# Output layers computed feature-major in pairs of row blocks, and one scheme of double pairs for all layers with 4096 inputs

### What is the reference?

```python
xn = layernorm(x)                                  # 8192 tokens x 2048
# branch A: 2048 -> 2 x 4096 -> 4096 -> 2048
xz = einsum('bsh,ih->bsi', xn, W_in)
a, z = split(xz, 2)                                # each 4096 wide
a = einsum('bsk,ik->bsi', a, conv_w)               # 4096 x 4096
A = einsum('bsi,hi->bsh', (a * D) * silu(z), W_out)
# branch B: 2048 -> 4096 -> 4096 -> 2048
h = relu(einsum('bpd,hd->bph', xn, W1) + b1)
h = relu(einsum('bpd,hd->bph', h, W2) + b2)        # 4096 x 4096
B = einsum('bpd,od->bpo', h, W3) + b3
out = x + A + B                                    # W_x, W_dt, b_dt do not reach the output
```

### What does the change do?

Layers 3 to 6 all go by one program now. The output layers have the weights as the stationary operand and 512 tokens as the moving one, as layers 3 and 4 had, so OUT is kept as features x tokens and turned by the host; the residual comes in as XT, and b3 is a column of constants. Layers 3 to 6 go by two row pairs at a time (g0, g1), with the next pairs named n0, n1 (N = q + 1). Weights come as single 512 KB blocks, and each weight sum overwrites one of its operands. `nested` can split products in these layers too, but `DEEP` is empty, so none is split there. The helper of the inner products (layers 0 to 2) waits for the weight sums after its first four matmuls. In the last step of a layer both pairs' products 6 and 7 end before the new layer's 5, 5, 2, 2, 3, 3, 4 begin.

Weight sums, combinations, and the last outputs (VectorE):

```diff
+            def sum_5(g):
+                w_loaded(g, 0)
+                w_loaded(g, 1)
+                e.tensor_tensor(blk(g, 1), blk(g, 0), blk(g, 1), ALU.add).then_inc(s_w[5], 1)
+            def sum_2(g):
+                w_loaded(g, 2)
+                w_loaded(g, 3)
+                e.tensor_tensor(blk(g, 2), blk(g, 2), blk(g, 3), ALU.add).then_inc(s_w[2], 1)
+            def sum_1(g):
+                e.wait_ge(s_m[3], done(g))
+                e.wait_ge(s_w[5], done(g))
+                e.tensor_tensor(blk(g, 0), blk(g, 0), blk(g, 3), ALU.add).then_inc(s_w[1], 1)
...
+            def sum_6(g):
+                used(2, g // 2)
+                e.wait_ge(s_w[1], done(g))
+                e.tensor_tensor(blk(g, 2), blk(g, 2), blk(g, 0), ALU.subtract).then_inc(s_w[6], 1)
+            def sum_7(g):
+                used(5, g // 2)
+                e.wait_ge(s_w[1], done(g))
+                e.tensor_tensor(blk(g, 1), blk(g, 1), blk(g, 0), ALU.subtract).then_inc(s_w[7], 1)
...
             def make_d(g):
                 e.wait_ge(s_s2, done(g))
-                whole(g, 5)
-                e.tensor_tensor(e_buf(g % 2), ps[banks(g)[0]][:], e_buf(g % 2), ALU.add).then_inc(s_d, 1)
+                m = 5 if g < G16 else 2
...
+            def close_out(g, b, src):
+                if g == L:
+                    e.wait_ge(s_resadd, 2)
+                    t = e.tensor_tensor(tile(g, b), src, tile(g, b), ALU.add)
+                else:
+                    tile_free(g, b)
+                    if layer(g) == 6:
+                        t = e.scalar_tensor_tensor(tile(g, b), src, b3_at(g, b), e_buf(g % 2), ALU.add, ALU.add)
+                    else:
+                        t = e.tensor_tensor(tile(g, b), src, e_buf(g % 2), ALU.add)
+                t.then_inc({"22": s_c22, "11": s_c11}[b], 1)
```

Products (TensorE):

```diff
+            def weights(q, m, i):
+                e.wait_ge(s_ws[m], 4 * nth(m, q) - (4 - i if q > Q1 else 0))
...
             def inner_a(q, m):
-                e.wait_ge(s_ws[m], 4 * nth(q))
-                if q == Q0:
-                    e.wait_ge(s_xt[m], 4)
+                e.wait_ge(s_w[m], done(2 * q + 1))
                 inner(q, m, 1, SCRATCH[m], 0, start=True)
+                weights(q, m, 1)
+                tokens(q, m, 1)
                 inner(q, m, 5, SCRATCH[m], 256).then_inc(s_ia[m], 1)
...
             def product_3(g):
-                e.wait_ge(s_d, done(g))
+                e.wait_ge(s_d if g < G16 else s_s2, done(g))
                 product(g, 3, banks(g)[0])
 
             def product_4(g):
-                e.wait_ge(s_s2, done(g))
+                e.wait_ge(s_s2 if g < G16 else s_d, done(g))
                 product(g, 4, banks(g)[1])
+            def product_5(g):
+                e.wait_ge(s_c22, done(g - 2))
+                product(g, 5, banks(g)[0])
+            def product_2(g):
+                e.wait_ge(s_c11, done(g - 2))
+                product(g, 2, banks(g)[1])
...
-                a, b, c = banks(g)
-                switch = g % NPAIR == 0
-                e.wait_ge(s_c22, done(g - 2))
-                product(g, 5, a)
-                e.wait_ge(s_c11, done(g - 2))
-                e.wait_ge(s_s2, done(g - 2))
-                product(g, 2, b)
-                if switch:
-                    product_6(g - 1)
-                    product_7(g - 1)
-                e.wait_ge(s_e, done(g - 2))
-                product(g, 1, c)
-                if not switch:
-                    product_6(g - 1)
-                    product_7(g - 1)
-                product_3(g)
-                product_4(g)
-            def o_product(x, m):
...
-                    for tp in (2 * u, 2 * u + 1):
-                        lo = (tp % 2) * CW
-                        for k in range(16):
-                            if tp == 0 and first and m in s_f and k % 4 == 0:
-                                e.wait_ge(s_f[m], fbase(m, s) + k // 4 + 1)
-                            if tp == 0 and m in s_ow and k % 8 == 0:
-                                e.wait_ge(s_ow[m], 2 * x + k // 8 + 1)
-                            mm = e.matmul(ps[OB[m][u]][:, lo:lo + CW],
-                                          f[:, k * TH + tp * 128:k * TH + (tp + 1) * 128],
-                                          w[:, k * CW:(k + 1) * CW],
-                                          start=(m in (5, 2, 1) and k == 0 and tp % 2 == 0), stop=(k == 15),
-                                          skip_group_check=True)
-                    mm.then_inc(s_om[m], 1)
...
+                    product_6(g1)
+                    product_7(g1)
+            def first_pairs(q):
+                g0, g1 = 2 * q, 2 * q + 1
+                product_5(g0)
+                product_5(g1)
+                product_2(g0)
+                product_2(g1)
+                product_3(g0)
+                product_3(g1)
+                product_4(g0)
+            first_pairs(G16 // 2)
+            for q in range(G16 // 2, QL + 1):
+                g0, g1, N = 2 * q, 2 * q + 1, q + 1
+                last = N in QFIRST or N > QL
...
+                else:
+                    product_1(g0)
+                    product_4(g1)
+                    product_1(g1)
+                    product_6(g0)
+                    if last:
+                        product_6(g1)
+                    product_7(g0)
+                if last:
+                    product_7(g1)
+                    if N <= QL:
+                        first_pairs(N)
...
+                else:
+                    product_5(2 * N)
+                    product_6(g1)
+                    product_7(g1)
+                    product_2(2 * N)
+                    product_5(2 * N + 1)
+                    product_3(2 * N)
+                    product_2(2 * N + 1)
+                    product_3(2 * N + 1)
+                    product_4(2 * N)
```

The sums at a change of layer (VectorE):

```diff
+            def form_3(s):
+                blocks(s, "12")
+                if s == 3:
+                    e.wait_ge(s_m[4], done(G16 - 1))
+                else:
+                    e.wait_ge(s_m[6], done(BASE[s] - 1))
+                pieces(s, 3, 4)
...
+            def first_sums(q):
+                s = layer(2 * q)
+                form_4(s)
+                make_d(2 * q)
+                form_1(s)
+                make_d(2 * q + 1)
+                sum_1(2 * q)
+                gate_12(2 * q)
+                sum_1(2 * q + 1)
+                gate_12(2 * q + 1)
...
+                elif N in QFIRST or N > QL:
+                    if x1:
+                        for i in (2, 3, 4):
+                            inner_sum(q, 1, i)
+                    sum_6(g0)
+                    gate_21(g0)
+                    sum_6(g1)
+                    if x1:
+                        inner_12(q, 1)
+                    sum_7(g0)
+                    gate_21(g1)
+                    sum_7(g1)
+                    if x1:
+                        inner_22(q, 1)
+                    make_e(g0)
+                    close6(g0)
+                    if N <= QL:
+                        sum_5(n0)
+                    make_e(g1)
+                    if N > QL:
+                        add_rest("22")
+                        add_rest("11")
+                    close6(g1)
+                    if N <= QL:
+                        sum_5(n1)
+                        form_3(s + 1)
+                    close7(g0)
+                    close7(g1)
+                    if N <= QL:
+                        sum_2(n0)
+                        sum_2(n1)
+                        first_sums(N)
```

Loads (SyncE) and stores (GpSimd), with the places in OUT:

```diff
+            q = G16 // 2
+            for i0, gs in ((0, (2 * q, 2 * q + 1)), (2, (2 * q, 2 * q + 1)), (0, (2 * q + 2, 2 * q + 3))):
+                for g in gs:
+                    for i in (i0, i0 + 1):
+                        e.wait_ge(s_m[7], done(G16 - 6 + WSLOT[(g, i)] // 2))
+                        load_block(g, i)
+            for q in range(G16 // 2, QL + 1):
+                g0, g1, N, M = 2 * q, 2 * q + 1, q + 1, q + 2
+                x1 = nested(1, q)
+                xn = N <= QL and nested(5, N)
+                if N <= QL:
+                    e.wait_ge(s_m[4], done(g0))
+                    e.wait_ge(s_w[1], done(g0))
+                    load_block(2 * N, 2)
...
+                if N <= QL:
+                    e.wait_ge(s_m[4], done(g1))
+                    e.wait_ge(s_w[1], done(g1))
+                    load_block(2 * N, 3)
...
+                if N <= QL:
+                    e.wait_ge(s_m[6], done(g0))
+                    load_block(2 * N + 1, 2)
...
+                if N <= QL:
+                    e.wait_ge(s_m[7], done(g0))
+                    load_block(2 * N + 1, 3)
...
+                if M <= QL:
+                    e.wait_ge(s_m[6], done(g1))
+                    load_block(2 * M, 0)
...
+                if M <= QL:
+                    e.wait_ge(s_m[7], done(g1))
+                    load_block(2 * M, 1)
+                    load_block(2 * M + 1, 0)
```

(311 more changed lines are left out.)

862 lines of the change are left out of this document (368 added, 494 removed).

### Where does the old version spend its time?

The page is one execution under the profiler, slowest core; times in us unless marked ns, Lnnn a source line. Parts: engine busy times, 40 slices in busy tenths (PEclk is TensorE's granted clock), DMA queues, the critical chain, the costliest instruction groups (busy, mean ns, idle before and its releaser), DMA issues.

```text
span 1770.9 us, 29419 instructions; the slowest of 8 cores (1766.6 to 1770.9 us)
## 1 busy us (share of the span) xinstructions
PE 1737.3 (98%) x10792; PEld 1053.0 (59%) x10792; DVE 1027.0 (58%) x1505; ACT 298.6 (17%) x571; POOL 151.1 (9%) x176
## 2 busy tenths in 40 slices
PE   5899999999999999999999999999999999999999
PEld 3456666666666544444444444444444888888888
DVE  6777777787777874444454743333334733356443
ACT  4222233333343200000000011111111100000000
POOL 0000000000000100000000000000000111112221
PEclk9999999999999999999999999999999999999999
DMA  9445544455455723443336633223336766997653
GB/s 283 131 159 167 160 152 156 165 167 167 137 178 177 259 75 140 143 143 136 106 116 215 237 119 119 88 91 119 119 119 217 223 134 135 210 265 138 116 106 56
DMA packets 64684, 272.00 MB, mean 154 GB/s; under 512 B 6560, under 2 KB 24480, under 8 KB 49056
## 3 DMA queue, kind: packets, MB, share of 16 engines
q1 hardware_dynamic: 31552, 169.88, 29.6%
q0 software_dynamic: 32448, 91.76, 19.4%
q10 hardware_dynamic: 544, 8.47, 1.9%
HBM read 211.37 MB, written 67.11 MB: 157 GB/s over the span
## 4 chain that ended last, share of the span: by engine, by line
PE 95%; DMA 2%; DVE 2%; issue 1%; SPq 0%; ACT 0%; DVEq 0%; ACTq 0%
PE ps L591 61%; PE ps L763 22%; PE ps L628 11%; DMA sW<-X 2%; PE ps L566 1%; DVE sF L817 0%; DVE sW L836 0%; SPq L338 0%; SPq L343 0%; DVE sST L784 0%; DVE sF L859 0%; DVE sF L856 0%; DVE sW L848 0%; DVE sW L845 0%; DVE sW L850 0%
## 5 line engine op out<-in xcount | busy, mean ns | idle before, releaser
L591 PE MATMUL ps<-sF,sW 128*128 128x512 bf16 (+1 forms) x5104 | 1131.9, 380 | 0.7 <-DVE sM L887 0.4
L591 PEld LDWEIGHTS ps<-sF,sW 128*128 128x128 f16 x5104 | 499.1, 98 | 566.8 <-issue 3.6
L836 DVE TENSOR_TENSOR sW<-sW 128x1024 f16<-128x1024 f16 (+1 forms) x390 | 341.5, 905 | 152.0 <-DMA sW<-W 113.9
L763 PE MATMUL ps<-sW,sF 128*128 128x256 f16 x3584 | 391.6, 273 | 0.0
L763 PEld LDWEIGHTS ps<-sW,sF 128*128 128x128 bf16 x3584 | 350.5, 98 | 41.2
L628 PE MATMUL ps<-sF,sW 128*128 128x256 f16 x1848 | 231.5, 273 | 5.8 <-DVE sW L850 5.8
L628 PEld LDWEIGHTS ps<-sF,sW 128*128 128x128 f16 x1848 | 180.8, 98 | 65.4 <-issue 7.5
L1316 ACT ACTIVATE sM<-ps 128x512 f32<-128x512 f32 x78 | 46.5, 596 | 490.8 <-PE ps L591 473.4
L887 DVE TENSOR_TENSOR sM<-ps,sM 128x512 f32<-128x512 f32 x78 | 53.8, 689 | 122.9 <-ACT sM L1316 122.9
L817 DVE TENSOR_TENSOR sF<-sF 128x2048 bf16<-128x2048 bf16 (+1 forms) x86 | 99.4, 1222 | 3.0 <-DMA sF<-H2S 2.0
L526 POOL DMA_DIRECT2D OUT<-sM x62 | 74.1, 1223 | 294.1 <-DVE sM L1164 122.8
(11 more groups left out here) (59 smaller groups left out, 559.8 us busy)
## 6 DMA issues: line engine op xcount, KB each, us to landing
sW<-W SPq DMA_DIRECT2D x48, 1024.0 KB, 9.7
sW<-WC SPq DMA_DIRECT2D x32, 1024.0 KB, 8.0
sW<-WX SPq DMA_DIRECT2D x32, 512.0 KB, 5.7
sW<-WZ SPq DMA_DIRECT2D x32, 512.0 KB, 4.9
sW<-W SPq DMA_DIRECT2D x32, 512.0 KB, 4.9
sW<-WO SPq DMA_DIRECT2D x16, 1024.0 KB, 8.2
OUT<-sM POOLq DMA_DIRECT2D x62, 256.0 KB, 5.5
ZS<-sM POOLq DMA_DIRECT2D x16, 512.0 KB, 5.1
```

Source lines behind the costliest of these rows:

```text
L591: mm = e.matmul(ps[bank][:], w[:, k * 128:(k + 1) * 128], x[:, k * TH:(k + 1) * TH], start=(m in (5, 2, 1) and k == 0), stop=(k == nk - 1) ...
L763: mm = e.matmul(ps[OB[m][u]][:, lo:lo + CW], f[:, k * TH + tp * 128:k * TH + (tp + 1) * 128], w[:, k * CW:(k + 1) * CW], start=(m in (5, 2 ...
L836: e.tensor_tensor(w_at(g, m), raw(g, a), raw(g, b), op).then_inc(s_w[m], 1)
```

### How long did it take before?

| what | us |
|---|---|
| time, median of 3 | 1770.6 |
| time of the profiled execution | 1772.44 |
| its span, slowest core (fastest core) | 1770.9 (1766.6) |
| TensorE busy | 1737.3 |
| VectorE busy | 1027.0 |
| ScalarE busy | 298.6 |
| GpSimd busy | 151.1 |
| matmuls of the output layers (3584 of 256 columns) | 391.6 |
| matmuls of layers 3 and 4 (3584 of 512 columns) | 774.7 |

### Faster or slower?

The edit cost 0.53% of the run time.

The kernel after took 1781.0 us (median of 5 executions: 1779.4, 1780.3, 1781.0, 1998.1 and 2008.4 us) against 1770.8 us for the kernel before, measured again beside it: a ratio of 1.0053, with a 95% interval of 1.0033 to 1.0073. It is slower by about 0.5%. Some executions of several kernels here took 1845 us and more whatever the kernel; medians count them, ratios leave them out.

The account below looks back on a forecast made before the run. The prediction took TensorE to bound the kernel wherever the change acts. From 1770.6 us it took 4.4 for matmul pace and 1.3 for the inner products, and added 1 for new gaps: 1766 us, range 1763.8 to 1769.5.

Parts of the forecast that it names:

- The pace of the wide matmuls: Output layers: 1792 matmuls of 512 columns at 215.9 ns replace 3584 of 256 at 109.2 ns, 4.4 us less.
- The inner products: Layers 0 to 2: four matmuls ahead of the weight-sum wait, for each of three products, may save about 1.3 us.
- I allow 1 us in all for new gaps: Layer changes and steady order: about 14 us before the first summed form is wanted, some 5 us per form; 1 us added.
- The way to the other side: Loads at layer changes make forms or sums late by 3 us at three changes: about 1775 us; slower by over 0.2%, 0.09.
- The end stays one combination and a 256 KB store: Kernel's end: still one combination of 0.69 us and a 256 KB store, so no term in the sum.

### Why was the prediction wrong?

Main cause: at the change from layer 5 to layer 6, TensorE waits 6.0 to 11.3 us, by core, for one 512 KB weight block, and its granted clock falls meanwhile (to 0.50 on the slowest core), which costs a further 1.7 to 3.1 us (the lengthening of the stretch from the inner products to the last matmul, less the wait). At the end the program closes some 2.5 us later, because GpSimd's last accumulating store and the DRAIN behind it end after everything else. With the accumulating stores of layer 5's last two steps cut from 256 KB to 8 KB each and GpSimd's last store left out, the kernel took 1765.8 us, 0.30% less than before (interval 0.18% to 0.41%), in place of 1781.0. That is close to the 1766 us predicted, but it is a kernel with part of its output missing: it shows where the time went, not a time that was reached.

- **The pace of the wide matmuls: right.** The prediction gave 4.4 us for running the output layers 512 columns at a time. With the accumulating stores cut, and so without the wait, the stretch from the last inner matmul to the last matmul is 1169.7 us on every core, against 1174.0 to 1175.9 before: 4.3 us or more less. The output layers now run at 215.9 ns per matmul, as layers 3 and 4 did.
- **The inner products: right in size, in part by luck.** It gave 1.3 us for letting four matmuls run ahead of the wait for weight sums, the same gain at each of three products. The idle time before them fell by 1.0 us, from 5.8 to 4.8 us, but unevenly: the three waits of 1.95, 3.51 and 0.29 us became 1.24, 3.50 and none. The longest did not shrink; why is not shown.
- **"I allow 1 us in all for new gaps": wrong, and this is the step that failed.** It counted how soon the first summed form was wanted, and how long a form takes. It did not follow the two weight blocks that the new scheme can only load when products 6 and 7 of the last step have freed the buffers (slots) that they go into, because sums overwrite blocks. In the trace of the slowest core the second of them was issued at 1562.4 us, and TensorE stood idle for it from 1576.2 us on. Its landing needed 23.6 us, and its sum 1.2 us more: ahead of it in SyncE's queue stood a 2 MB token block that landed only at 1577.3 us, and accumulating stores took 22% of the DMA engines' time from 1520 to 1600 us. Moving that one token block behind the late weights took the kernel from 1781.0 to 1774.1 us, and loading the token blocks through GpSimd to 1774.8 us. Cutting the accumulating stores alone removed the wait on all cores: on the slowest the block then landed in 5.6 us.
- **The way to the other side: the right mechanism, with the wrong size and chance.** The prediction named late loads at the changes of layer, at 3 us for each of three changes, 1775 us, and gave slower by over 0.2% a chance of 0.09. It came at one change only, at 13.8 us on the slowest core with the slow matmuls behind the wait. At the change from layer 4 to 5 the same late blocks landed within 15.7 us, with no accumulating stores beside them and with the token blocks in GpSimd's queue, and TensorE did not wait.
- **"The end stays one combination and a 256 KB store": wrong by some 2.5 us.** That is true of SyncE, which finishes 3.4 us after the last matmul's start before and after. But the new order ends with product 6 of both row pairs and then product 7 of both, and only the last pair's results go out by SyncE. GpSimd's last accumulating store is therefore issued 1.6 us before the last matmul and not 5.3 us, and its closing DRAIN, 3.2 us long, ends 2.5 us after SyncE. At the 0.9 us that the DRAIN took before, it would have ended 0.1 us after SyncE, so the late store and the longer DRAIN make the loss together; what lengthened the DRAIN stays open. Leaving that store out, in the kernel with small stores, took the stretch behind the last matmul from 8.7 to 8.9 us down to 3.6 to 3.9 us.

That the kernel before did not wait at this change, with its DMA engines as busy (a share of 1.01 to 1.10 from 1540 to 1590 us), is read from its trace alone: it issued the last weights of layer 6's first chunk at 1537.5 us, over 30 us ahead of that chunk's products. That the late release of the slots is the other half of the cause is argued from this. An earlier release of the slots in the new scheme was not tried.

### What carries over to other kernels?

When a scheme reuses its slots in place, list for every load the event that frees its slot and the product that needs it, and take the time to landing from the busiest stretch of the profile, not from its median: here 4.6 to 7.2 us in the median over the kernel and 23.6 us where it mattered. In a saturated stretch, issue the small transfer that is wanted next ahead of the large one that is wanted later, and count accumulating stores by the DMA time that they take, which here was more per MB than that of the loads. Look at the end of every engine's program, the storing engine's too, when the order of the last products changes.

### What did the runs show of the hardware that was not expected?

- GpSimd's closing DRAIN, which the views do not count as busy, took 0.9 us before, 3.2 us after, 4.7 us with the token blocks loaded through GpSimd, and 5.5 to 5.6 us in the two kernels with small accumulating stores. What sets its length stays open; it cost nothing where it ended before SyncE.
- From 1520 to 1600 us of the changed kernel, the accumulating stores took 22.2% of the engines' time for 2.65 MB and SyncE's loads 63.3% for 14.34 MB. Over 80 us that is 17.8 and 50.6 us of all 16 engines, 6.7 us per MB against 3.5. The packets differ as well, 1.8 KB on average in the stores (1456 packets) and 6.5 KB in the loads (2221), so what of this is the accumulating is not shown.
- The five of SyncE's loads that were followed one by one landed in the order of their issue (1565.1, 1569.3, 1577.3, 1583.4, 1586.0 us). The Trainium skill, page "DMA: Bandwidth & Descriptors", section "Queues, rings and completion order", says that each DMA engine consumes a ring's descriptors in order, but that completion need not be in the order of issue; in this trace none of these five overtook another.
- The wait of 11.3 us cost TensorE's clock as well: granted 0.93 in the ten microseconds in which it began, 0.50 in the next ten and 0.89 in the ten after that.
